# Rounded three-part second products for part of the feed-forward units, shorter first-layer gates, and TensorE work ahead of the first item

### What does this kernel compute?

```python
# F0: 8 experts of width 512, the top 2 of a softmax, and one shared expert
probs = softmax(flat @ router_w.T)
topk_p, topk_i = top_k(probs, 2)
topk_w = topk_p / maximum(topk_p.sum(-1, keepdims=True), 1e-09)
out = sum_e square(relu(flat @ w_fc[e].T)) @ w_proj[e].T * combine[:, e]   + shared
# F1: 64 experts of width 64, top 8, sigmoid weights, and one shared expert
w = sigmoid(sel) / (sum(sigmoid(sel)) + 1e-08)
out = sum_e w_e * (silu(xf @ W_up[e]) @ W_down[e])   + shared
# A0, A1: 16 heads, window of 64 keys
```

### Which lines change?

Units 10 to 17 of F0, and units 0 to 6 and 16 of F1, form the second product as three fp32r matmuls a chunk, as the first product does. Their h is rounded by GpSimd (F0) or ScalarE (F1), and VectorE (GpSimd for unit 6 of F1) takes the difference. The second-layer weights of both products come through the staging buffers; the units 7 to 15 get f32 weights by a later transfer over the same place. The first-layer gate takes the exponential of half the logits, keeps the top two by a mask, and divides by the root of the sum of squares: 9 steps of VectorE in place of 17, and one power on GpSimd. Ahead of the first item TensorE runs 32 matmuls on constants; ScalarE rounds the third weight piece behind the exponential of the first gate, no longer ahead of it.

```diff
 STAGES = 4
 UP0 = (256, 512, 768, 768, 768, 768, 768)
 DOWN0 = 6
+SPLIT0 = 10
 PHASES = ("F0", "A0", "F0", "F1", "A1", "F1")
 LAST = len(PHASES) - 1
+POOL_LO = (6, 7, 9, 10)
+WHOLE = (7, 8, 9, 10, 11, 12, 13, 14, 15)
 def takes(kind, c):
+    if kind == "F1" and c in WHOLE:
+        return dict(act="act", h="dve")
     if kind == "F1":
-        return dict(act="act", h="dve")
+        return dict(act="act", h="dve", hi="act", lo="pool" if c in POOL_LO else "dve")
+    if c >= SPLIT0:
+        return dict(act="act", h="act", hi="pool", lo="dve")
     return dict(act="act", h="act")
...
 GATE_ACT = {("F0", "F0"): 12, ("F0", "F1"): 12, ("F1", "F1"): 11, ("A0", "F0"): 18, ("A1", "F1"): 17}
-GATE_SQRT = {("F0", "F0"): 13, ("A0", "F0"): 20}
+GATE_SQRT = {("F0", "F0"): 13, ("A0", "F0"): 19}
 GATE_DVE = {
-    ("F0", "F0"): {11: (1, 2), 12: (3, 4, 5, 6, 7, 8, 9, 10), 13: (11, 12, 13, 14), 14: (15, 16, 17)},
+    ("F0", "F0"): {11: (1, 2), 12: (3, 4, 5), 13: (6, 7, 8), 14: (9,)},
     ("F0", "F1"): {11: (1, 2), 12: (3, 4), 13: (5, 6, 7, 8), 14: (9, 10, 11), 15: (12, 13, 14, 15)},
     ("F1", "F1"): {11: (1, 2, 3), 12: (4, 5, 6, 7), 13: (8, 9, 10, 11), 14: (12, 13, 14, 15)},
-    ("A0", "F0"): {17: (1, 2), 18: (3, 4, 5), 19: (6, 7, 8, 9, 10), 20: (11, 12, 13, 14), 21: (15, 16, 17)},
+    ("A0", "F0"): {17: (1, 2), 18: (3, 4, 5), 19: (6, 7, 8), 20: (9,)},
     ("A1", "F1"): {17: (1, 2, 3, 4), 18: (5, 6, 7, 8), 19: (9, 10, 11), 20: (12, 13, 14, 15)},
 }
...
-        P0 = add_pieces(w0_in, flat(w0hi), flat(w0lo), UP0, lambda n: (0, 0, -1 if n < STAGES else 3 * n - 10))
+        P0 = add_pieces(w0_in, flat(w0hi), flat(w0lo), UP0, lambda n: (0, 0, -1 if n < 3 else max(1, 3 * n - 10)))
+        P0D = add_pieces(w0d_in[:, 2 * SPLIT0 * D:], flat(w0dhi)[:, 2 * SPLIT0 * D:], flat(w0dlo), even((NC0 - 2 * SPLIT0) * D),
+                         lambda n: (0, 0, 9 + 2 * n))
         PA0 = add_pieces(wqkv_in, wqkv_hi[:], wqkv_lo[:], even(3 * HEADS * DH0), lambda n: (0, 1, 3 + 3 * n))
-        P1 = add_pieces(w1_in, flat(w1hi), flat(w1lo), even(NC1 * P),
-                        lambda n: (2, (3 + 5 * n) // NU0, (3 + 5 * n) % NU0))
+        P1 = add_pieces(w1_in, flat(w1hi), flat(w1lo), even(NC1 * 256),
+                        lambda n: (2, (3 + 5 * n // 2) // NU0, (3 + 5 * n // 2) % NU0))
         PA1 = add_pieces(wa1_in, wa1_hi[:], wa1_lo[:], even(1024 + P), lambda n: (3, 0, 8 + 4 * n))
...
-            for i in range(P0[1], P1[0]):
+            for i in range(P0D[1], len(pieces)):
                 piece_in(i)
-            for i in range(P1[0], P1[0] + 3):
-                piece_in(i)
-            sp.wait_ge(y_done.sem, y_done.at(2, 0, 0))
-            sp.dma_start(flat(w1d), w1d_in).then_inc(dma_w1d, 16)
-            for i in range(P1[0] + 3, len(pieces)):
-                piece_in(i)
+            sp.wait_ge(w_lo, P1[1])
+            for c in WHOLE:
+                sp.dma_start(w1d[:, 2 * c - 1:2 * c + 1, P:2 * P],
+                             w1_in.rearrange("p (c k) -> p c k", k=256)[:, 2 * c - 1:2 * c + 1, P:2 * P]).then_inc(dma_w1d, 16)
...
-                pool.wait_ge(gate_dve.sem, gate_dve.at(ph, it, 10))
-                nc.gpsimd.tensor_tensor(g_sq[:].rearrange("p t k -> p (t k)"), g_w[:].rearrange("p t k -> p (t k)"),
-                                        phalf[:], ALU.pow).then_inc(gate_sqrt.sem, 1)
+                pool.wait_ge(gate_dve.sem, gate_dve.at(ph, it, 8))
+                nc.gpsimd.tensor_tensor(g_s[:, 1, :], g_s[:, 0, :], nhalf[:], ALU.pow).then_inc(gate_sqrt.sem, 1)
...
+            def parts_of_unit(ph, it, c):
+                g, n = slot(ph, it, c), width(ph, c)
+                h, hi, lo = h_f[:, g % HR, 0:n], hhi[:, g % RING, 0:n], hlo[:, g % RING, 0:n]
+                if TAKES[g].get("hi") == "pool":
+                    pool.wait_ge(*h_made.at(g))
+                    pool.wait_ge(down_done.sem, down_done.at(ph, it, c + 1 - RING))
+                    nc.gpsimd.tensor_scalar(hi, h, 1.0, 1.0, ALU.mult, ALU.mult).then_inc(hi_made.by(g), 1)
+                if TAKES[g].get("lo") == "pool":
+                    pool.wait_ge(*hi_made.at(g))
+                    nc.gpsimd.tensor_tensor(lo, h, hi.bitcast(F32), ALU.subtract).then_inc(lo_made.by(g), 1)
...
                 g = slot(ph, it, c)
                 act.wait_ge(*act_made.at(g))
+                h = h0[:, g % RING, :]
+                if c >= SPLIT0:
+                    h = h_f[:, g % HR, :]
+                    before = last_lo(g)
+                    if before is not None:
+                        act.wait_ge(*lo_made.at(before))
+                elif down_done.past(ph, it, c + 1 - RING):
+                    act.wait_ge(down_done.sem, down_done.at(ph, it, c + 1 - RING))
+                nc.scalar.activation(h, r_f[:, g % RR, :], ACT.Square).then_inc(h_made.by(g), 1)
+            def hi_of(ph, it, c):
+                g, n = slot(ph, it, c), width(ph, c)
+                act.wait_ge(*h_made.at(g))
                 if down_done.past(ph, it, c + 1 - RING):
                     act.wait_ge(down_done.sem, down_done.at(ph, it, c + 1 - RING))
-                nc.scalar.activation(h0[:, g % RING, :], r_f[:, g % RR, :], ACT.Square).then_inc(h_made.by(g), 1)
+                nc.scalar.activation(hhi[:, g % RING, 0:n], h_f[:, g % HR, 0:n], ACT.Copy).then_inc(hi_made.by(g), 1)
...
                         cwt_of(ph, it)
+                    if c >= 1 and c - 1 not in WHOLE:
+                        hi_of(ph, it, c - 1)
...
             xt_hi_of(0, 0, MISC)
-            pieces_hi(0, 0, -1)
+            piece_hi(0)
             gate_act_of(0, 0)
...
                 if k == 1:
                     dve.wait_ge(logits.sem, logits.at(ph, it, 1))
                 elif k == 3:
+                    dve.wait_ge(warm_made, 2)
+                elif k == 6:
                     dve.wait_ge(gate_exp.sem, gate_exp.at(ph, it, 1))
-                elif k == 15:
+                elif k == 9:
                     dve.wait_ge(gate_sqrt.sem, gate_sqrt.at(ph, it, 1))
                 if step.past(ph, it, k - 1):
                     dve.wait_ge(step.sem, step.at(ph, it, k - 1))
                 lg = bank[MISC][:, 0:BT * 2 * E0].rearrange("p (t s e) -> p t e s", t=BT, s=2)
-                top, total, inv, den, denc, dinv = (g_s[:, i, :] for i in range(6))
+                den, root = g_s[:, 0, :], g_s[:, 1, :]
                 if k == 1:
                     nc.vector.tensor_reduce(g_l[:], lg, AX_X, ALU.add).then_inc(logits_read.sem, 1)
                     dve.wait_ge(logits_read.sem, logits_read.at(ph, it, 1))
-                    ins = nc.vector.tensor_reduce(top, g_l[:], AX_X, ALU.max)
+                    for j in range(BT):
+                        ins = nc.vector.max(g_mx[:, j, :], g_l[:, j, :])
                 elif k == 2:
-                    ins = nc.vector.tensor_tensor(g_e[:], g_l[:], bc(top, E0), ALU.subtract)
+                    ins = nc.vector.tensor_tensor(g_e[:], g_l[:], bc(g_mx[:, :, 0], E0), ALU.subtract)
                 elif k == 3:
-                    ins = nc.vector.tensor_reduce(total, g_x[:], AX_X, ALU.add)
+                    ins = nc.vector.tensor_copy(g_top[:, :, 0:2], g_mx[:, :, 0:2])
                 elif k == 4:
-                    ins = nc.vector.reciprocal(inv, total)
+                    for j in range(BT):
+                        ins = nc.vector.match_replace(g_rep[:, j, :], g_top[:, j, :], g_l[:, j, :], -3e38)
                 elif k == 5:
-                    ins = nc.vector.tensor_tensor(g_p[:], g_x[:], bc(inv, E0), ALU.mult)
+                    ins = nc.vector.tensor_tensor(g_m[:], g_l[:], g_rep[:], ALU.not_equal)
                 elif k == 6:
-                    for j in range(BT):
-                        ins = nc.vector.max(g_mx[:, j, :], g_p[:, j, :])
+                    ins = nc.vector.tensor_tensor(g_p[:], g_x[:], g_m[:], ALU.mult)
                 elif k == 7:
-                    ins = nc.vector.tensor_tensor(den, g_mx[:, :, 0], g_mx[:, :, 1], ALU.add)
+                    ins = nc.vector.tensor_tensor(g_q[:], g_p[:], g_p[:], ALU.mult)
                 elif k == 8:
-                    ins = nc.vector.tensor_scalar(denc, den, 1e-9, None, ALU.max)
+                    ins = nc.vector.tensor_reduce(den, g_q[:], AX_X, ALU.add)
                 elif k == 9:
-                    ins = nc.vector.reciprocal(dinv, denc)
-                elif k == 10:
-                    ins = nc.vector.tensor_tensor(g_w[:], g_mx[:, :, 0:2], bc(dinv, 2), ALU.mult)
-                elif k == 11:
-                    for j in range(BT):
-                        ins = nc.vector.max_index(g_ix[:, j, :], g_mx[:, j, :], g_p[:, j, :])
-                elif k == 12:
-                    ins = nc.vector.tensor_copy(g_if[:], g_ix[:, :, 0:2])
-                elif k == 13:
-                    ins = nc.vector.tensor_tensor(g_m[:, 0], iota8.unsqueeze(1).broadcast_to([P, BT, E0]),
-                                                  bc(g_if[:, :, 0], E0), ALU.is_equal)
```

(141 more changed lines are left out.)

### What does the profiler show before the change?

The page is one execution under the profiler, slowest core; times in us unless marked ns, Lnnn a source line. Parts: engine busy times, 40 slices in busy tenths (PEclk is TensorE's granted clock), DMA queues, the critical chain, the costliest instruction groups (busy, mean ns, idle before and its releaser), DMA issues.

```text
span 394.7 us, 7552 instructions; the slowest of 8 cores (390.5 to 394.7 us)
## 1 busy us (share of the span) xinstructions
PE 364.9 (92%) x2520; PEld 314.1 (80%) x2520; DVE 198.9 (50%) x772; ACT 254.1 (64%) x635; POOL 97.7 (25%) x209
## 2 busy tenths in 40 slices
PE   3399999999999987999999999999699989999996
PEld 2299999986776767999899999998476657899995
DVE  4642325027566471452352674644868865565441
ACT  2488888758777456988887364443869865364341
POOL 2630403005444352332200200010647750000000
PEclk9999999999999999999999999999879998999999
DMA  7992013000000004511001832630000000631620
GB/s 149 303 257 85 2 40 81 0 2 1 2 2 1 2 0 139 164 26 55 0 2 21 199 82 72 140 65 0 1 2 3 2 1 8 186 82 41 169 79 13
DMA packets 13641, 24.49 MB, mean 62 GB/s; under 512 B 1985, under 2 KB 5442, under 8 KB 13474
## 3 DMA queue, kind: packets, MB, share of 16 engines
q1 hardware_dynamic: 13602, 24.01, 22.9%
HBM read 23.48 MB, written 0.52 MB: 61 GB/s over the span
## 4 chain that ended last, share of the span: by engine, by line
PE 81%; DVE 6%; ACT 4%; issue 3%; POOL 3%; DMA 2%; SPq 1%; ACTq 0%; DVEq 0%; POOLq 0%
PE bank L1433 30%; PE bank L1320 11%; PE bank L1321 10%; PE bank L1322 10%; PE bank L1657 4%; PE bank L1680 4%; PE bank L1623 3%; PE bank L1646 2%; PE bank L1367 2%; DVE masked L1224 2%; DMA stage<-in_w 2%; PE bank L1648 2%; PE bank L1529 2%; ACT probs L891 2%; PE bank L1682 1%
## 5 line engine op out<-in xcount | busy, mean ns | idle before, releaser
L796 ACT ACTIVATE r_f<-bank 128x512 f32<-128x512 f32 (+1 forms) x140 | 82.1, 588 | 67.9 <-PE bank L1322 66.1
L1433 PE MATMUL bank<-h,w0d 128*128 128x256 f32 x288 | 74.1, 379 | 0.4 <-ACT acc_sb L746 0.4
L1433 PE MATMUL bank<-h,w1d 128*128 128x256 f32 x264 | 67.2, 380 | 0.0
L891 ACT ACTIVATE probs<-masked,negmax 128x128 f32<-128x128 f32 (+1 forms) x128 | 53.5, 421 | 19.4 <-DVE negmax L1224 18.9
L719 POOL TENSOR_SCALAR probs<-probs,rsums 128x128 f32<-128x128 f32 (+1 forms) x128 | 50.7, 410 | 44.7 <-DVE rsums L1238 44.4
L1224 DVE CUSTOM_DVE_ANT_0 masked<-bank,consts 128x128 f32<-128x128 f32 (+1 forms) x128 | 36.0, 318 | 49.6 <-PE bank L1648 48.5
L1433 PEld LDWEIGHTS bank<-h,w0d 128*128 128x128 f32 x288 | 49.1, 189 | 4.7 <-ACT h L804 0.8
L1320 PE MATMUL bank<-xehi,w0hi 128*128 128x256 f32 x128 | 46.5, 364 | 2.9 <-DVE xelo L1147 2.9
L1433 PEld LDWEIGHTS bank<-h,w1d 128*128 128x128 f32 x264 | 45.7, 190 | 4.2
L1320 PE MATMUL bank<-xthi,w1hi 128*128 128x256 f32 x132 | 48.1, 364 | 0.0
L804 ACT ACTIVATE h<-r_f 128x512 f32<-128x512 f32 x72 | 45.4, 632 | 1.8
(11 more groups left out here) (156 smaller groups left out, 702.6 us busy)
## 6 DMA issues: line engine op xcount, KB each, us to landing
spread<-rows SPq DMA_DIRECT2D x40, 256.0 KB, 4.8
stage<-in_w SPq DMA_DIRECT2D x10, 384.0 KB, 6.2
w0d<-in_w0d SPq DMA_DIRECT2D x6, 384.0 KB, 7.6
w1d<-in_w1d SPq DMA_DIRECT2D x1, 2112.0 KB, 9.7
stage<-in_wqkv SPq DMA_DIRECT2D x4, 384.0 KB, 8.6
wout<-in_wout SPq DMA_DIRECT2D x1, 512.0 KB, 7.5
sel<-in_sel SPq DMA_DIRECT2D x1, 384.0 KB, 10.8
stage<-in_wa SPq DMA_DIRECT2D x1, 384.0 KB, 3.6
```

Of the source, the lines that this page charges most:

```text
L796: nc.scalar.activation(r_f[:, g % RR, 0:n], bank[g % UPB][:, 0:n], func).then_inc(act_made.by(g), 1)
L891: ins = nc.scalar.activation(dst, src, ACT.Exp, bias=negmax[:, u % PR, t:t + 1], scale=-1.0, accum_out=sums[:, u % PR, t:t + 1])
L1433: mm = nc.tensor.matmul(acc_of(it), wd[:, ch, :], h0[:, s % RING, cols], start=start, stop=stop)
```

### How fast was the old version?

| what | before |
|---|---|
| time, median of 3 runs | 396.26 us (396.01 to 396.62) |
| the profiled execution | 396.52 us; span of its slowest core 394.7 us |
| TensorE matmuls busy | 364.9 us (92% of the span) |
| ScalarE, VectorE, GpSimd busy | 254.1, 198.9, 97.7 us |
| TensorE on the chain that ended last | 81% of the span; the second product (L1433) 30% |
| f32 matmuls of the second product | 288 for F0, 264 for F1 |
| Relu or Silu of a unit on ScalarE (L796) | 588 ns each |
| Square of a unit on ScalarE (L804) | 632 ns each |
| multiplication of a unit on VectorE (L1195) | 690 ns each |
| rounding of 128x512 to fp32r on GpSimd (L646) | 620 ns |

### What was predicted before the run?

The prediction took TensorE to bound the kernel in the feed-forward stages. It summed 396.3 - 11 (second products) - 4 (start) - 1 (gates) + 3 (new roundings and differences) to about 383 us, 377 to 390 with 8 chances in 10.

### What happened to the run time?

New time over old: 1.006, so slower.

| | time, us | ratio to the kernel before |
|---|---|---|
| before | 396.43 (median of 16) | |
| the change | 398.65 (median of 16) | 1.006, 95% interval 1.0049 to 1.007 |

The change makes the kernel 0.6% slower, about 2.4 us. The profiled execution of after took 398.34 us, the span of its slowest core 396.2 us.

What follows compares the result with a forecast made beforehand.

Steps and rivals of the forecast that it cites:

- The start: Before the first items: shorter gate, exponential no longer behind the second weight piece, earlier TensorE work; counted as 4 us less.
- The shorter gates before the third stage: Gates ahead of the third stage, with fewer VectorE steps, were to give 1 us more.
- 62 units at 0.18 us: Feed-forward second products: six rounded matmuls at 0.68 us replace f32 ones at 0.86 in 62 units, 11 us less.
- Five units of lag cover the latency: Changed feed-forward units: five units of lag hide the new roundings and differences; 3 us given back for VectorE's added work.
- VectorE some 5 us busier in a second-layer item: VectorE gets some 5 us more where busy 18.06 of 25, gates and layernorm behind in order; within the 3 us given back.
- The way to end slower that was named: VectorE, in order, holds every third changed unit up 1.3 us: 26 us against 16 saved, 406 us; slower had chance 0.06.

### Why was the prediction wrong?

The forecast was 383 us and faster; measured were 398.65 us and 0.6% slower. **The main cause: the rounded parts cost 7.0 us in place of gaining some 8, because VectorE, which works in program order, finished late two small steps on which TensorE's next item hangs.** Without the rounded parts the kernel took 391.4 us (ratio 0.988); with all of them kept and only those two steps moved ahead in VectorE's program it took 389.6 us (0.984), where the change as it stands is at 1.006. The two steps are the difference `xelo` that the rounding of the next item's gated x leaves, and the normalised x. In the kernel before, and without the rounded parts, TensorE waits for neither at these places.

- *The start, forecast 4 us less.* Right in size. With the start and the gates alone, and all second products as before, the kernel gained 1.2%, about 4.6 us. How much is due to the gates, how much to the order of the weight pieces and how much to the matmuls on constants was not taken apart.
- *The shorter gates before the third stage, forecast 1 us.* Nothing came: that stretch took 103.4 us before and 103.7 with the start and the gates alone. The chain of the change runs there through the output product of the attention (3.81 us of matmuls, ending at 147.98), and the transposition of the gated x follows it directly; the gate was not the last wait.
- *62 units at 0.18 us, 11 us less.* The mechanism was right and the size over a third too large. The six rounded matmuls were priced at 0.68 us from one stretch with 0.11 to 0.12 us a matmul; in the change twelve of them take 1.44 us, and a unit with the f32 product takes 1.57. 62 times 0.13 is about 8 us.
- *"Five units of lag cover the latency", with 3 us given back.* This is the step that failed. The lag covers a unit's own product: in the profile no wait of TensorE's matmuls of 0.3 us or more ended with a rounded part of h. What it did not cover is other work in the same queue. At the border of the two items of the third stage, VectorE formed the difference of the next item's gated x at 179.9 us, 3.4 us after its rounding was ready, behind a weight piece and two units' differences. TensorE waited 2.6 us, and on six of eight cores its granted clock then fell to half (0.51 for 3.4 us on one of them). With that one difference moved ahead of all three, the ratio went from 1.006 to 0.995, 4.4 us: 2.9 us in the third stage, 1.0 us at the same border of the first.
- *VectorE some 5 us busier in a second-layer item, with layernorm behind it.* Seen, and not followed to its end: the normalised x came behind two multiplications and two differences, and then took 1.58 us in place of 0.60, beside a difference that the change had given to GpSimd. TensorE waited 1.0, 1.0 and 1.5 us for it in three of the four items. With this step one unit earlier (and the other one moved too), the ratio went from 0.995 to 0.984, 4.2 us. That both its place and this overlap made the wait is read from the trace; which of the two weighs more was not tried.
- *The way to end slower that was named,* every third changed unit held up by its own rounding and difference, is not what happened. It was the right engine and the wrong work.

Neither layer's parts alone do it. Over the start and the gates alone, those of the first layer cost 0.2% (ratio 0.990 with them, a difference within the intervals) and those of the second 0.5% (0.993); together 1.8%. Both add to GpSimd and VectorE in the third stage: the first layer's roundings and differences, and eleven weight pieces in place of six for the second.

With both moves the parts gain 1.6 us over the start and the gates alone (0.988 to 0.984), not 8. What there is of it comes with the second layer's parts: with f32 products in the first layer and the normalised x moved, the kernel took 389.7 us, as long as with both layers' parts and both moves (389.6). The third stage still takes 105.4 and 32.1 us against 103.7 and 31.1 without parts, 2.7 us more where its 16 changed units should have saved 2.1; there TensorE waits 0.95 and 1.15 us for gated x from GpSimd and 1.4 us for the second layer's gates, 3.5 us of these 4.8. This is read from the trace, and what the kernel would gain without these waits was not tried.

### What carries over to other kernels?

When work moves from the engine that bounds a kernel to the others, don't price it only against the latency of its own result. List what else stands in the receiving engines' programs, find the short steps that release the next item (a split, a normalisation, a gate), and see what the new work puts in front of them, and beside them on the other engine: here two such steps, of 0.7 us and less where nothing disturbs them, decided over 8.6 us. A wait of TensorE may cost more than its length: here the clock behind one was halved, and that cost 1.3 us more.

### What did the runs show of the hardware?

GpSimd and VectorE slowed each other down. The difference on VectorE and the rounding of 128x512 on GpSimd in the change (core 7, all instructions on the tile: ns least/median/most):

```profile
L1183 DVE TENSOR_TENSOR hlo<-h_f,hhi x60: 415/683/1304, 32.9 to 386.4; 128x512 fp32r<-128x512 f32 x56, 128x256 fp32r<-128x256 f32 x4
...
L699 POOL TENSOR_SCALAR hhi<-h_f x32: 611/619/1357, 29.9 to 210.3; 128x512 fp32r<-128x512 f32 x32
```

The longest of each ran at the same time as an instruction of the other engine: the rounding of 1357 ns beside the difference of a weight piece, the difference of 1304 beside the rounding of a weight piece, and one half of the normalised x took 1321 ns beside a difference on GpSimd, where it took 340 without one. The Trainium skill, page "SBUF — State Buffer", section "Who interferes with whom", says that only the port pair shared by these two engines causes contention, and that a VectorE instruction with two inputs in SBUF contends with a GpSimd instruction that reads SBUF; the trace agrees with its 619 and 1357 ns.

A fall of the granted clock to half followed a wait of 2.62 us on six cores of eight; on two cores the same wait was followed by no fall. The difference is 1.3 us for that stretch. The Trainium skill, page "TensorE: Matmul & The Clock Gate", Part 1, says that the gate passes half or all of the pulses by how busy the engine has lately been; the granted 0.51 and 1.00 agree.
